# A longer x buffer, a new order of the opening, and other banks for the short global groups

## What was changed

There are six buffers for x in place of four; the first six tiles use a buffer each, later ones four in turn, and the loads of tiles 4 and 5 stand behind the first load of the V weights. The masks are loaded from another queue, and the V weights ahead of the weights of queries and keys. A logarithm of one column is issued on ScalarE before anything else. Statistics of the next tile, with their logarithm and exponential, are emitted between the evictions of a tile's transposes; of the first four tiles a quarter of the evictions goes to VectorE, of the later ones none. Projections wait for the tiles that they read and no longer for a block of four. The main body has a new order, in which the first four attention steps draw from an empty stream. `proj_kg` and `proj_vg` take the one of the banks 5 and 7 that the next product with V doesn't use, once 16 products have been issued.

```diff
...
@@ -168,7 +168,8 @@
 
 
     xnfm = at("xnfmt", ND * T, BF16, X2)
-    xt = [at("xt%d" % i, D, F32, HM + 8 * KB * i) for i in range(4)]
+    xt = [at("xt%d" % i, D, F32, o) for i, o in enumerate(
+        (HM, HM + 8 * KB, HM + 16 * KB, HM + 24 * KB, GU + 8 * KB, HM + 56 * KB))]
     n1 = [at("n1t%d" % i, D, BF16, HM + 32 * KB + 4 * KB * i) for i in range(8)]
     wqk = [at("wqkt%d" % i, D, BF16, HM + 64 * KB + 4 * KB * i) for i in range(4)]
     wvt = at("wvt", ND * 256, BF16, WD + 8 * KB)
@@ -232,9 +233,8 @@
     t_id = dma("act", s_c[0], ident[:, :], id_in[:, :])
     dma("act", s_c[1], lnw[:, :], lnw_in[:, :])
     t_ln = dma("act", s_c[1], lnb[:, :], lnb_in[:, :])
-    t_mask = dma("act", s_c[2], mask[:, :], mk_in[:, :])
     t_eps = op("dve", lambda e: e.memset(epsv[:, :], EPS))
-    t_msplit = dma("act", s_c[4], msplit[:, :], ms_in[:, :])
+    op("act", lambda e: e.activation(stat_slot(7)["sq"], epsv[:, 0:1], AF.Ln), t_eps)
     for b in pg + pt + vg[0] + vg[1] + [zg]:
         t_zero = op("dve", lambda e, b=b: e.memset(b[:, :], 0.0))
 
@@ -246,9 +246,13 @@
     t_wv = {}
     t_wvfree = {}
 
-    def load_x1(tt):
-        t_x1[tt] = dma("sp", s_x[tt % 4], xt[tt % 4][:, :], x_in[tt * 128:(tt + 1) * 128, :],
-                       t_n1.get(tt - 4))
+    def xslot(tt):
+        return tt if tt < 6 else (tt - 6) % 4
+
+    def load_x1(tt, *toks):
+        t_x1[tt] = dma("sp", s_x[xslot(tt)], xt[xslot(tt)][:, :],
+                       x_in[tt * 128:(tt + 1) * 128, :],
+                       t_n1[tt - 6 if tt < 10 else tt - 4] if tt >= 6 else None, *toks)
 
     def wslot(h, q):
         return 2 * (h % 2) + q
@@ -259,15 +263,19 @@
             t_wqk[(h, q)] = dma("pool", s_wqk[s], wqk[s][:, :], src[h],
                                 t_wqkfree.get((h - 2, q)), *toks)
 
-    def load_wv(j):
-        t_wv[j] = dma("pool", s_wv, wvt[:, :], wv_in[j], t_wvfree.get(j - 1))
+    def load_wv(j, *toks):
+        t_wv[j] = dma("pool", s_wv, wvt[:, :], wv_in[j], t_wvfree.get(j - 1), *toks)
+
 
     for tt in range(4):
         load_x1(tt)
     t_g = dma("pool", s_g, g_fm[:, :], g_in[:, :])
-    load_wqk(0, t_x1[2])
-    load_wv(0)
-
+    t_mask = dma("sp", s_c[2], mask[:, :], mk_in[:, :])
+    t_msplit = dma("sp", s_c[4], msplit[:, :], ms_in[:, :])
+    load_wv(0, t_x1[2])
+    load_wqk(0)
+    load_x1(4, t_wv[0])
+    load_x1(5)
     bfree = {}
 
 
@@ -277,16 +285,17 @@
         sl = stat_slot(tt % 4)
         for e4 in range(4):
             t1 = op("dve", lambda e, e4=e4: e.bn_stats(
-                sl["blk"](e4), xt[tt % 4][:, e4 * 512:(e4 + 1) * 512]), t_x1[tt])
+                sl["blk"](e4), xt[xslot(tt)][:, e4 * 512:(e4 + 1) * 512]), t_x1[tt])
         t_rstd1[tt] = rstd_exp_ln(sl, t1)
 
     def ln1_norm(tt):
         sl = stat_slot(tt % 4)
         t_n1[tt] = op("dve", lambda e: e.tensor_scalar(
-            n1[tt % 8][:, :], xt[tt % 4][:, :], sl["mean"], sl["rstd"], ALU.subtract, ALU.mult),
+            n1[tt % 8][:, :], xt[xslot(tt)][:, :], sl["mean"], sl["rstd"], ALU.subtract, ALU.mult),
             t_rstd1[tt], t_n1free.get(tt - 8))
-        if tt + 4 < NT:
-            load_x1(tt + 4)
+        for nx in (tt + 6, tt + 4):
+            if nx < NT and (nx < 10) == (nx == tt + 6):
+                load_x1(nx)
 
 
     t_xn = {}
@@ -324,7 +333,8 @@
                     t2 = op("dve", lambda e, c=c, dst=dst, src=src: e.tensor_scalar(
                         dst, src, lnw[:, c:c + 1], lnb[:, c:c + 1], ALU.mult, ALU.add), t1, t_ln)
             bfree[k] = t2
-            t_xn.setdefault(tiles[0] // 4, {})[who] = t2
+            for tt in tiles:
+                t_xn.setdefault(tt, {})[who] = t2
             yield 4
 
 
@@ -340,27 +350,35 @@
         npj[0] += 1
         return (0, 1)[npj[0] % 2]
 
-    def proj_kq(h, q, b):
+    def proj_kq(h, q, b, pair=None):
+
         w = wqk[wslot(h, q)]
         bank = pj_bank()
         dst = (kb, qb)[q][h % 2]
+        c0, n = (b * 512, 512) if pair is None else (b * 512 + pair * 256, 256)
+        toks = [t for i in range(c0 // 128, (c0 + n) // 128) for t in t_xn[i].values()]
         for dc in range(ND):
             t1 = op("pe", lambda e, dc=dc: e.matmul(
-                pb[bank][:, :], w[:, dc * 128:(dc + 1) * 128],
-                xnfm[:, dc * T + b * 512:dc * T + (b + 1) * 512],
+                pb[bank][:, 0:n], w[:, dc * 128:(dc + 1) * 128],
+                xnfm[:, dc * T + c0:dc * T + c0 + n],
                 start=(dc == 0), stop=(dc == ND - 1)),
-                t_wqk[(h, q)], *t_xn[b].values(), bfree.get(bank), inc=(dc == ND - 1))
+                t_wqk[(h, q)], *toks, bfree.get(bank), inc=(dc == ND - 1))
             if dc < ND - 1:
-                yield 2
+                yield n // 256
         t_wqkfree[(h, q)] = t1
         bfree[bank] = t_kq[(h, q, b)] = op("act", lambda e: e.activation(
-            dst[:, b * 512:(b + 1) * 512], pb[bank][:, :], AF.Copy,
+            dst[:, c0:c0 + n], pb[bank][:, 0:n], AF.Copy,
             scale=QSCALE if q else 1.0), t1, t_s.get((h - 2, NT - 1)))
-        yield 2
+        yield n // 256
+
+    def spare_bank():
+
+        n = nstep[0] - 2
+        return pj_bank() if n < 16 else 7 - 2 * (n // 4 % 2)
 
     def proj_kg(h):
         w = wqk[wslot(h, 0)]
-        bank = pj_bank()
+        bank = spare_bank()
 
         def f(e):
             for dc in range(ND):
@@ -379,16 +397,17 @@
             t1 = op("pe", lambda e, dc=dc: e.matmul(
                 pb[bank][:, 0:256], xnfm[:, dc * T + tt * 128:dc * T + (tt + 1) * 128],
                 wvt[:, dc * 256:(dc + 1) * 256], start=(dc == 0), stop=(dc == ND - 1)),
-                t_wv[j], *t_xn[tt // 4].values(), bfree.get(bank), inc=(dc == ND - 1))
+                t_wv[j], *t_xn[tt].values(), bfree.get(bank), inc=(dc == ND - 1))
             if dc < ND - 1:
                 yield 1
         t_wvfree[j] = t1
         out = dst[:, tt * 256:(tt + 1) * 256]
         if who == "act":
-            t2 = op("act", lambda e: e.copy(out, pb[bank][:, 0:256]), t1,
+            t2 = op("act", lambda e: e.copy(out, pb[bank][:, 0:256]), t1, t_n1[4] if j == 1 else None,
                     t_pv.get((2 * j - 3, NT - 1)))
         else:
             t2 = op("dve", lambda e: e.tensor_copy(out, pb[bank][:, 0:256]), t1,
+                    t_n1[4] if j == 1 else None,
                     t_pv.get((2 * j - 3, NT - 1)))
         bfree[bank] = t_v[(j, tt)] = t2
         yield 1
@@ -602,50 +621,62 @@
         ln1_norm(tt)
 
 
-    lnq = [0]
-    ln1_stats(0)
+    def S(tt):
+        if tt < NT:
+            ln1_stats(tt)
+        return
+        yield
+
+    def N(tt):
+        if tt < NT:
+            ln1_norm(tt)
+        return
+        yield
+
+    def SN(*tiles):
+        return chain(*[g for tt in tiles for g in (S(tt + 1), N(tt))])
+
+    def tr(*tiles, banks=AA):
+        return transposed(list(tiles), banks)
+
+    def V(*tiles):
+        return vt(0, tiles, "act")
+
+    def P(h, q, b):
+        return proj_kq(h, q, b)
+
+    AAAD = ((6, "act"), (7, "act"), (6, "act"), (7, "dve"))
+    run(S(0), N(0))
     for tt in range(4):
-        ln1_next()
-        run(transposed([tt], AA))
-    load_wqk(1, t_x1[6])
-    ln1_next()
-    run(proj_kg(0), kq(0, 0))
-    ln1_next()
-    run(proj_vg(0), vt(0, range(0, 2), "act"), turn_vg(0), transposed([4, 5], AD))
-    ln1_next()
-    run(vt(0, range(2, 4), "act"))
-    ln1_next()
-    run(transposed([6, 7], AD))
-    ln1_next()
-    run(kq(0, 1))
-    ln1_next()
-    st = weave(vt(0, range(4, 8), "act"), transposed([8, 9], AD), 8)
+        st = tr(tt, banks=AAAD)
+        draw(st, 8)
+        if tt < 3:
+            run(S(tt + 1), st, N(tt + 1))
+        else:
+            run(st)
+    load_wqk(1, t_x1[7])
+    run(V(0, 1, 2, 3), proj_vg(0), S(4), proj_kg(0), turn_vg(0), N(4), P(0, 0, 0), S(5), N(5))
+    run(weave(P(0, 1, 0), tr(4, 5), 4), S(6), V(4, 5), N(6), S(7))
+    st = chain(N(7), weave(chain(proj_kg(1), P(1, 0, 0)), tr(6, 7), 4))
+    for t in range(4):
+        step((0, t), iter(()), 6)
+    run(st, S(8), V(6, 7), N(8), P(0, 0, 1), S(9), N(9), S(10))
+    run(weave(chain(P(0, 1, 1), SN(10), P(1, 1, 0)), tr(8, 9), 8))
+    run(weave(chain(SN(11), P(1, 0, 1), P(1, 1, 1)), tr(10, 11), 8))
+    run(V(8, 9, 10, 11), SN(12), P(0, 0, 2), SN(13))
+    run(weave(chain(P(0, 1, 2), SN(14), P(1, 0, 2)), tr(12, 13), 8))
+    run(SN(15))
+    st = weave(chain(P(1, 1, 2), V(12, 13)), tr(14, 15), 8)
+    for t in range(4, 8):
+        step((0, t), st, 20)
     run(st)
-    ln1_next()
-    run(proj_kg(1), kq(1, 0))
-    ln1_next()
-    st = weave(kq(1, 1), transposed([10, 11], AD), 8)
-    for t in range(0, 4):
-        step((0, t), st, 16)
-    run(st)
-    ln1_next()
-    st = chain(kq(0, 2), vt(0, range(8, 12), "act"))
-    for t in range(4, 6):
-        step((0, t), st, 16)
-    ln1_next()
-    for t in range(6, 8):
-        step((0, t), st, 16)
-    run(weave(st, transposed([12, 13], AD), 8))
-    ln1_next()
-    ln1_next()
```

(19 more changed lines are left out.)

## The computation

```python
# x: (8, 2048, 2048) f32, one sequence a core; 16 heads of 128, window 256, 16 global tokens, hidden 5632
def attn(x, global_tokens, ln_scale, ln_bias, Wq, Wk, Wv, Wo):
    xn = layernorm(x) * ln_scale + ln_bias
    xg = concat([global_tokens, xn], axis=1)
    Q, K, V = (heads(xg @ W.T) for W in (Wq, Wk, Wv))
    scores = Q K^T * 128 ** -0.5 + mask      # band of 256 back, and all 16 global keys
    out = (softmax(scores) V)[:, 16:] @ Wo.T
    return out + x
def ffn(x, ...):                             # int weights 0..255, zero point 128, a scale per row
    return qlinear(silu(qlinear(x, gate)) * qlinear(x, up), down)
x = layernorm(x + attn(x))
x = layernorm(x + ffn(x))
```

## The kernel as it stood

| what | value |
|---|---|
| median of 3 runs | 2994.1 us (2993.99 to 2994.6) |
| profiled execution: its time | 2993.01 us |
| profiled execution: span of the slowest core | 2991.5 us |
| TensorE busy | 2894.2 us (97%) |
| VectorE busy, ScalarE busy | 1151.7 us (38%), 546.5 us (18%) |
| TensorE busy in the first 160 us | 102.5 us, so 57.5 us idle |
| TensorE's share of the chain that ended last | 94% |

### One profiled run, no edit

The page is one execution under the profiler, slowest core; times in us unless marked ns, Lnnn a source line. Parts: engine busy times, 40 slices in busy tenths (PEclk is TensorE's granted clock), DMA queues, the critical chain, the costliest instruction groups (busy, mean ns, idle before and its releaser), DMA issues.

```text
span 2991.5 us, 43313 instructions; the slowest of 8 cores (2985.0 to 2991.5 us)
## 1 busy us (share of the span) xinstructions
PE 2894.2 (97%) x16362; PEld 1494.2 (50%) x16656; DVE 1151.7 (38%) x2697; ACT 546.5 (18%) x1414; POOL 213.7 (7%) x349
## 2 busy tenths in 40 slices
PE   4799999999999999999999999999999999999998
PEld 2566666666664444444444444444444444444443
DVE  5645666666666563211212111111222333212224
ACT  5433333333332111011110000000111111100000
POOL 0000000000000000000000100010000000102220
PEclk9899999999999999999999999999999999999999
DMA  7132414232315563343444625575555555639443
GB/s 208 66 58 47 75 33 75 47 61 47 54 28 169 179 195 114 72 84 71 81 74 74 109 36 106 106 133 138 117 126 113 120 120 128 117 80 196 75 75 119
DMA packets 94093, 293.63 MB, mean 98 GB/s; under 512 B 9024, under 2 KB 33984, under 8 KB 82624
## 3 DMA queue, kind: packets, MB, share of 16 engines
q0 software_dynamic: 46224, 172.05, 34.1%
q1 hardware_dynamic: 46656, 118.02, 11.4%
q10 hardware_dynamic: 1008, 0.77, 0.1%
HBM read 412.51 MB, written 50.33 MB: 155 GB/s over the span
## 4 chain that ended last, share of the span: by engine, by line
PE 94%; DVE 2%; issue 2%; ACT 1%; DMA 1%; DVEq 0%; ACTq 0%; SPq 0%; POOLq 0%
PE pb L843 40%; PE pb L890 20%; PE pb L348 13%; PE pb L379 7%; PE pb L779 7%; PE pb L455 1%; PE pb L521 1%; ACT xnfmt L320 1%; DVE smt L279 0%; PE pb L761 0%; PE pb L495 0%; PE pb L526 0%; PE pb L497 0%; PE pb L309 0%; DMA xt<-x 0%
## 5 line engine op out<-in xcount | busy, mean ns | idle before, releaser
L843 PE MATMUL pb<-xn2t,wgt 128*128 128x512 bf16 x2760 | 632.6, 379 | 3.0
L843 PE MATMUL pb<-xn2t,wut 128*128 128x512 bf16 x2760 | 632.3, 379 | 2.9
L348 PE MATMUL pb<-xnfmt,wqkt 128*128 128x512 bf16 x1948 | 507.9, 382 | 18.2 <-ACT kgt L371 8.0
L857 DVE SCALAR_TENSOR_TENSOR hmidt<-pb,sutt,silt 128x512 bf16<-128x512 f32 x176 | 132.1, 750 | 906.9 <-PE pb L843 897.2
L890 PE MATMUL pb<-wdt,hmidt 128*128 128x512 bf16 x2008 | 442.4, 379 | 3.0 <-DVE wdt L740 0.7
L843 PEld LDWEIGHTS pb<-xn2t,wut 128*128 128x128 bf16 x2816 | 275.5, 98 | 332.3
L843 PEld LDWEIGHTS pb<-xn2t,wgt 128*128 128x128 bf16 x2816 | 275.5, 98 | 332.0
L853 ACT ACTIVATE silt<-pb,sgtt 128x512 f32<-128x512 f32 x176 | 120.0, 687 | 1280.9 <-PE pb L843 1280.7
L890 PEld LDWEIGHTS pb<-wdt,hmidt 128*128 128x128 bf16 x2048 | 200.2, 98 | 243.2 <-issue 2.2
L379 PE MATMUL pb<-wvt,xnfmt 128*128 128x256 bf16 x2048 | 268.1, 275 | 2.4 <-ACT zgt L413 2.3
L348 PEld LDWEIGHTS pb<-xnfmt,wqkt 128*128 128x128 bf16 x2048 | 173.8, 98 | 143.6 <-issue 20.7
(11 more groups left out here) (87 smaller groups left out, 1964.6 us busy)
## 6 DMA issues: line engine op xcount, KB each, us to landing
wgt<-wg POOLq DMA_DIRECT2D x88, 512.0 KB, 5.7
wut<-wu POOLq DMA_DIRECT2D x88, 512.0 KB, 7.6
wdt<-wd POOLq DMA_DIRECT2D x64, 512.0 KB, 5.7
xt<-x SPq DMA_DIRECT2D x16, 1024.0 KB, 8.6
v1t<-x SPq DMA_DIRECT2D x16, 1024.0 KB, 5.0
r2sp<-v1t SPq DMA_DIRECT2D x16, 1024.0 KB, 3.9
wdx<-wd POOLq DMA_DIRECT2D x24, 512.0 KB, 6.4
wqkt<-wk POOLq DMA_DIRECT2D x16, 512.0 KB, 8.7
```

Of the source, the lines that this page charges most:

```text
L348: t1 = op("pe", lambda e, dc=dc: e.matmul(pb[bank][:, :], w[:, dc * 128:(dc + 1) * 128], xnfm[:, dc * T + b * 512:dc * T + (b + 1) * 512], ...
L843: ins = e.matmul(pb[bank][:, :], w[gu][:, dc * 128:(dc + 1) * 128], xn2[p][:, dc * 1024 + tc * 512:dc * 1024 + tc * 512 + 512], start=(dc ...
L857: bfree[bu] = sil_free[s] = op("dve", lambda e, bu=bu, s=s, hsl=hsl: e.scalar_tensor_tensor(hsl, pb[bu][:, :], sut[:, hb:hb + 1], silt[s][ ...
```

## Forecast, written ahead of the run

TensorE sets the end, 98% busy behind the opening, so idle time in the opening can be won. Gains of 3 + 10 + 8 less 4 lost make 17 us, giving 2977 us, range 2964 to 2989.

## Timing with the edit

Run time went down by 0.54%.

| what | before | after |
|---|---|---|
| median time | 2994.35 us (2993.99 to 2995.44, 4 runs) | 2978.15 us (2977.68 to 2979.32, 4 runs) |
| ratio | | 0.9946 (0.9929 to 0.9963) |
| profiled execution: its time, slowest span | 2993.01, 2991.5 us | 2978.62, 2977.1 us |
| TensorE busy | 2894.2 us | 2889.3 us |
| VectorE, ScalarE busy | 1151.7, 546.5 us | 1140.6, 562.9 us |

The kernel is 16.2 us faster. Some executions show the cores of one die, or of both, at a lower granted clock and take some per cent longer; they are left out of all times and ratios here, and of the one trace that shows such a clock only cores and stretches at a clock of 1.00 are used.

What follows compares the result with a forecast made beforehand.

Steps and rivals of the forecast that it cites:

- the 3 for the first stretch: First four tiles: normalise starts 3.7 us earlier, tile period 6 to 6.5 us, counted as 3 us gained.
- the 10 less 4 for the rest of the opening: Between 60 and 160 us: x sooner and transposes woven into projections gain 10 us; attention steps without projections lose 4.
- the 8 for the short global groups: Global key and value groups on product banks: following projections no longer wait for an eviction just begun, 8 us gained.
- The step that failed: First stretch: first normalise near 11.7 us, 3.7 earlier, then a tile period of 6 to 6.5 us; 3 us gained.
- bare steps: Attention steps with no projection to draw, four first and the last two of the first head: 4 us lost.
- The strongest way to a slower kernel: Near 2997 us if six bare steps cost 3 us each, tile period reaches 7, weave adds nothing; slower: 0.07.
- the 21 us counted: Gains before losses: 3 us first stretch, 10 us between 60 and 160 us, 8 us global groups.

## Looking back

### Why the prediction was right

The time forecast was 2977 us, within 2964 to 2989, and 2978.15 was measured. Both places of the gain were named in advance. Of the sum, 3 + 10 + 8 - 4, the 3 for the first stretch had the wrong sign (2.5 us lost), the 10 less 4 for the rest of the opening measured 9.0, and the 8 for the short global groups 7.7. That the first two errors partly cancel is luck.

**The main cause.** The gain of 16.2 us comes from two places. The first is the order of the opening: from the last transpose of tile 3 to the first keys of head 2 the kernel takes 135.2 us, before 144.2. In the old order, statistics of later tiles stood on VectorE ahead of work that TensorE waited for; with those of the last four tiles left out of the old kernel that stretch takes 134.7 us, and with the old order put into the new kernel 144.4. The second are the short groups of the 16 global tokens: on banks that the projections don't use, they no longer make the projection behind them wait for an eviction. From head 2 to head 15 the kernel takes 684.2 us, before 691.9, and with the old banks put back 691.7. The first 40 us give 2.5 us back.

**The first stretch: predicted 3 us shorter, measured 2.5 us longer.** The step that failed said that the first normalise starts 3.7 us sooner and that the tiles then follow at 6 to 6.5 us, so that the stretch gains 3. The normalise did start sooner, by 3.6 us as a mean of the cores, but the first eviction by 0.4 only. The bias that it adds had been in flight for 15.2 us and landed only then (core 4, at 17.3); the prediction had not asked what else that eviction waits for. And the distance between tiles became 7.04 us, where it was 6.07. The prediction saw the next normalise queue behind the quarter of the evictions that moved to VectorE, and put too small a price on it. With all evictions on ScalarE the distance was 6.08 us. Neither is worth much in the end: with the bias loaded first or with ScalarE alone head 2 begins 1.5 and 1.4 us sooner, and the time is 0.9941 of before in both, 0.9946 without, which the intervals don't tell apart.

The instruction orders that set these distances are those of the program. That ScalarE and VectorE run strictly first in, first out is stated by the Trainium skill, page "TensorE: Matmul & The Clock Gate", section "Architectural detail: the array is 16× 32×32, not 1× 128×128"; the timelines here agree, as a normalise whose own inputs were there at 20.70 us began only at 22.15, behind a quarter of evictions on VectorE that ran from 21.13 for 1.10.

**The middle of the opening: predicted 10 us less 4 for bare steps, measured 9.0 net.** The amount was too low by 3. That difference hangs on where the opening is cut: from the first projection on, which starts at 42.2 us in both kernels, the gain is 6.5. The reason given was incomplete. The prediction spoke of waits for transposed tiles and their evictions. Of the three largest waits, those of 2.9 and 2.2 us were attention steps: their masking and normalising queued on VectorE behind 2.5 us of statistics and 1.3 of normalise of later tiles, and ScalarE's exponentials and copies behind that. The third, 5.1 us, was of the kind that the prediction named: the transposes of tiles 14 and 15 waited for their normalise, ahead of which VectorE took 2.5 us of statistics of tile 15. With the statistics of four tiles left out of the old kernel these 10.2 us fell to 2.8, and head 2 began 8.6 us sooner, without any change of order. The new order emits that work between projections. None of the three waits is left, but others took their place, 6.4 us at bare steps and 5.4 ahead of V projections, so that TensorE's idle time falls by 6.1 us; the other 2.9 us are busy time, at a granted clock of 0.94 in place of 0.91 (core 4). What the single moves within the new order are worth, such as the V projections ahead of the others, no run here separates.

**The bare steps cost 6.4 us, not 4.** The first four steps, which have no projection to draw, show waits of 2.0, 0.5 and 1.3 us, and the last two of the first head 1.8 and 0.8. The strongest way to a slower kernel (3 us a step, a tile distance of 7 us, and no gain beyond 10 of the 21 us counted) had its second condition come true, 7.04, and failed on the first and the third. Its own terms, 10 gained against 18 and 3 lost, give about 3005 us and not the 2997 that it names.

**Six buffers.** The prediction named them as one reason for the gain in the middle. With four buffers and the new order the kernel took 0.9949 of before, with six 0.9946, and head 2 began 1.7 us later. With six buffers and the old order the middle of the opening took 144.4 us, as before. They are no part of the main cause; a normalise waited for ScalarE's logarithm and exponential (31.0 us of VectorE's idle time before 130 us) and not for x (2.0 us).

**The global groups: predicted 8 us, measured 7.7.** The mechanism was right; that the size came out so close is partly luck. The prediction took 2.3 us off for two early key groups that keep the old banks, and these had cost 0.4; and it didn't see that the groups would wait on the other banks. They do, 3.0 us: three key groups wait for their bank, which holds products with V, to be evicted. Put back on the old banks, the groups brought 6.8 and 2.3 us of waits back, and the time went to 0.998 of before. The profile puts these waits down to the eviction of the global keys; what the projection needed, by the program, was the eviction of the projection ahead of them, which ended 0.06 us earlier at the key group of head 2.

**The early table load.** It moved 1.28 us off the way to the first normalise. The Trainium skill, page "ScalarE: Activation LUTs", section "What ACT_TABLE_LOAD costs", gives about 1283 ns for one; this trace agrees with 1.28 us. Its worth can't be seen here, because the eviction behind it waited for the bias anyway.

What stays open: by the trace the banks are worth 7.5 us, by the ratios and by the mean span of the eight cores about 10; and the stretches of the two traces add up to 13.7 us of the 16.2. The traces don't show where those 2 to 3 us lie.

### What to carry to other kernels

Where an in-order engine serves two streams, look at what stands ahead of the short urgent work in its queue: here 4 us of layer norm ahead of an attention step cost TensorE 2.2 and 2.9 us, and the statistics of one tile ahead of the normalise of the tiles that TensorE needed next were part of a wait of 5.1, though VectorE was busy for only 38% of the span. A short matmul group in a two-bank alternation leaves the bank of the group before it no time to be emptied, some 0.5 us each time here; give it a bank of its own, and ask what empties that one (here three waits of 1.0 us). Where a profile names the last event before a wait ended, look into the program for what the instruction waits for. When a start is moved forward, list all that the next instruction waits for, small loads included, before the microseconds are counted.

### What the runs showed of the hardware

An 8 KB load (the bias) issued at 2.0 us beside loads of 1 MB landed 15.2 us later. Issued ahead of them on their queue it landed in 1.6 us, but the first logarithm, which waits for the first tile, then ran at 12.98 us as a mean of the cores. In the five traces in which the bias is loaded as in the changed kernel that mean is 11.5 to 12.2.

Cores that run the same program end up to 5.7 us apart in one execution (2971.4 to 2977.1 us after the change), though they begin head 2 within 1.5 us of each other. Most of the gap opens about the output projection, where five of the cores show a wait of 2.0 to 2.8 us for a load and the other three none. Core 4 has it and core 2 not (TensorE's waits of after, core 4, from 862 to 1142 us):

```profile
PE pb L810 <- DMA aobt<-aosp: 2.2, 1, 2.2
```

The metric is the slowest core, and which cores meet that wait differs from trace to trace (before, cores 1, 3, 4 and 7). That a gain of 1 to 2 us in the opening disappears behind it fits the spans (1.9 us less on the mean of the cores with the bias loaded first, 0.6 on the slowest), but no run here shows it.
